# One tile of rows in three rounds fetched by SyncE, row by row, in place of a GpSimd gather

### What does this kernel compute?

```python
h_s = s @ lin1_ws * a * _inv(S_IN)
h_v = jnp.einsum('nci,cd->ndi', v, lin1_wv) * a[:, :, None] * _inv(V_IN)
hid = jax.nn.silu(edge_scalars @ fc_w1 * _inv(R))
w = hid @ fc_w2 * _inv(FC_HID)
w1, w2, w3, w4, w5 = jnp.split(w, [64, 128, 160, 192], axis=-1)
es = h_s[edge_src]
ev = h_v[edge_src]
m_s1 = w1 * es * e0
m_s2 = w4 * jnp.einsum('eci,ei->ec', ev, e1) * _inv(3)
m_v1 = (w2 * es)[:, :, None] * e1[:, None, :]
m_v2 = w3[:, :, None] * ev * e0[:, :, None]
m_v3 = w5[:, :, None] * jnp.cross(ev, e1[:, None, :]) * _inv(2)
...
agg_s = jax.ops.segment_sum(mid_s, edge_dst, num_segments=n) * inv_nn
agg_v = jax.ops.segment_sum(mid_v, edge_dst, num_segments=n) * inv_nn
...
x = _layernorm(x + layer(x))
```

### Which lines change?

SyncE fetches the last tile of the last quad of every third round, from round 6 on, 31 tiles in all. It loads the tile's 128 source indices into one partition (`listed`), reads them sixteen at a time into registers, and issues for each a DMA of one row of 640 bytes from `h_table` into a buffer `apart`, which has two slots of four tiles. The 128 DMAs of a tile are spread over three rounds, behind each round's node load and before its node store. Each slot has eight semaphores, one for sixteen rows. GpSimd gathers the other three tiles of that quad into the same buffer. SyncE's loop over rounds becomes a loop over six rounds with the fetches unrolled in it.

```diff
+BY_ROW = 3
+SPAN = 3
+SPECIALS = (ROUNDS - 4) // SPAN
+FETCH = 16
+FETCHES = P // FETCH
...
+def special(q):
+    I, u = q // RING, q % RING
+    return SPAN + 3 <= I < ROUNDS and (I - 3) % SPAN == 0 and u == RING - 1
...
+            nodes = [sp.alloc_register(f"node{j}") for j in range(FETCH)]
+
+            def load_list(n, v):
+                sp.dma_start(listed[0:1, v, :], io["src"][ds((n * SPAN + 3) * (RING * QT) + RING * QT - 1, 1), :]).then_inc(list_loaded[v], 16)
+
+            def fetch(k, v):
+                sp.load(nodes[:], listed[0:1, v, FETCH * k:FETCH * k + FETCH])
+                for j in range(FETCH):
+                    at = sp.snap(nodes[j], min_val=0, max_val=N - 1)
+                    r = FETCH * k + j
+                    sp.dma_start(apart[r:r + 1, v, BY_ROW, :], m.h[ds(at, 1), :]).then_inc(row_landed[v][k], 16)
...
+                if part is not None:
+                    for k in range(part * FETCHES // SPAN, (part + 1) * FETCHES // SPAN):
+                        fetch(k, v)
                 if storing and quads == RING:
                     node_store(R - 3, P, main)
...
+            def fetch_special(n, v, i, following):
+                sp.wait_ge(list_loaded[v], 16 * i + 16)
+                sp.sem_inc(loads_seen, 1)
+                sp.wait_ge(prod_ready, SPAN * RING * n + (4 - 2 * SPAN) * RING)
+                sp.sem_inc(loads_seen, 1)
+                for part in range(SPAN):
+                    round_of(SPAN * n + part + (3 - SPAN), RING, True, True, part, v)
+                if following:
+                    load_list(n + 2, v)
...
-                with sp.Fori(3, ROUNDS) as R:
+                with sp.Fori(0, (SPECIALS - 2) // 2) as i:
+                    fetch_special(2 * i + 1, 1, i, True)
+                    fetch_special(2 * i + 2, 0, i, True)
+                for n in range((SPECIALS - 2) // 2 * 2 + 1, SPECIALS + 1):
+                    fetch_special(n, n % 2, (n - 1) // 2, n + 2 <= SPECIALS)
+                for R in range(SPAN * SPECIALS + 3, ROUNDS):
                     round_of(R, RING, True, True)
...
+                to = apart[:, special_number(q) % 2, j, :] if special(q) else rows[:, u * QT + j, :]
                 nc.gpsimd.indirect_dma_start(
-                    out=rows[:, u * QT + j, :], out_offset=None, in_=m.h,
+                    out=to, out_offset=None, in_=m.h,
...
-                    for j in range(QT if q < QUADS - 1 else LAST_REAL):
+                    for j in range(LAST_REAL if q == QUADS - 1 else QT - special(q)):
...
-                dve.wait_ge(rows_loaded[u], 16 * (QT * I + tiles))
-                vec = rows[:, QT * u:QT * u + QT, :]
+                dve.wait_ge(rows_loaded[u], gathered[q])
+                if special(q):
+                    n = special_number(q)
+                    for k in range(FETCHES):
+                        dve.wait_ge(row_landed[n % 2][k], 16 * FETCH * ((n + 1) // 2))
+                    vec = apart[:, n % 2, :, :]
+                else:
+                    vec = rows[:, QT * u:QT * u + QT, :]
```

More of the change, by code:

```diff
@@ L440, in _, with special_number @@
             act.dma_start(m.h[done * P + P:N, :], hrow[0:LASTN, 0, 1, :]).then_inc(s_hout[0], 16)
+def special(q):
+    I, u = q // RING, q % RING
+    return SPAN + 3 <= I < ROUNDS and (I - 3) % SPAN == 0 and u == RING - 1
+def special_number(q):
+    return (q // RING - 3) // SPAN
 def edge_block(nc, io, m):
@@ L455, in edge_block @@
         rows = sb("rows", [P, RING * QT, F])
+        apart = sb("apart", [P, 2, QT, F])
+        listed = sb("listed", [1, 2, P], I32)
         prod = sb("prod", [P, PRING, QT, PW])
@@ L503, in edge_block @@
         rows_loaded = [sem(f"rows_loaded{u}") for u in range(RING)]
+        row_landed = [[sem(f"row_landed{v}{k}") for k in range(FETCHES)] for v in range(2)]
+        list_loaded = [sem(f"list_loaded{v}") for v in range(2)]
         pad_cleared = sem("pad_cleared")
@@ L547, in edge_block @@
         block = ctx.enter_context(nc.Block())
+        gathered = {}
+        counts = [0] * RING
+        for q in range(QUADS):
+            counts[q % RING] += 16 * (LAST_REAL if q == QUADS - 1 else QT - special(q))
+            gathered[q] = counts[q % RING]
         def weigh(out, w, vec, blocks, frm, axes, n):
@@ L634, in node_store, with round_of @@
                 sp.dma_start(io["out"][ds(k * P, width), :], bufs.yn[0:width, :]).then_inc(n_out, 16)
-            def round_of(R, quads, loading, storing):
+            nodes = [sp.alloc_register(f"node{j}") for j in range(FETCH)]
[7 more added lines that the diff above has]
+                    sp.dma_start(apart[r:r + 1, v, BY_ROW, :], m.h[ds(at, 1), :]).then_inc(row_landed[v][k], 16)
+            def round_of(R, quads, loading, storing, part=None, v=None):
                 if loading:
@@ L656, in _ @@
                 load_sources()
+                load_list(1, 1)
+                load_list(2, 0)
                 round_of(2, RING, True, False)
-                with sp.Fori(3, ROUNDS) as R:
+                with sp.Fori(0, (SPECIALS - 2) // 2) as i:
[4 more added lines that the diff above has]
+                for R in range(SPAN * SPECIALS + 3, ROUNDS):
                     round_of(R, RING, True, True)
@@ L1240 @@
         "x": x, "xT": xT, "xaT": xq[0:P], "aT": a.reshape(NBLK, P).T, "aP": strided(a[:, :whole]).reshape(CHUNKED, P).T, "xzT": xz.reshape(V, chunks, CB, P).transpose(2, 0, 1, 3).reshape(CB * V, chunks * P),
-        "srcT": src.reshape(TILES, P).T, "dstT": dst.reshape(TILES, P).T, "dst": dst.reshape(TILES, P),
+        "srcT": src.reshape(TILES, P).T, "src": src.reshape(TILES, P), "dstT": dst.reshape(TILES, P).T, "dst": dst.reshape(TILES, P),
         "tile_base": dst.reshape(TILES, P)[:, 0:1].T,
```

### What does the profiler show before the change?

How to read it: one execution, slowest core, us unless ns; L and a number is a source line. 1 busy time by engine, 2 the same in 40 slices (tenths; PEclk the granted TensorE clock), 3 DMA queues, 4 the chain that set the end, 5 groups by cost and what they waited for, 6 DMA issues and landing times.

```text
span 4773.3 us, 64588 instructions
## 1 busy us (share of the span) xinstructions
PE 3998.8 (84%) x18658; PEld 1611.5 (34%) x18658; DVE 2423.7 (51%) x7622; ACT 1984.8 (42%) x5178; POOL 2967.8 (62%) x3160
## 2 busy tenths in 40 slices
PE   8888888888888888888888888888888888888887
PEld 5233333333333333333333333333333333333333
DVE  5455555555545555455555554555455555555554
ACT  3344444444444444444444444434344444444444
POOL 3666666666666666666666666666666666666664
PEclk9999999999999999989999999999899899999999
DMA  6533333333333333434343333333334333333333
GB/s 218 147 105 102 105 102 106 102 104 102 106 101 106 103 106 102 108 97 106 102 108 102 105 101 106 103 99 102 102 101 106 100 105 103 106 102 103 102 106 84
DMA packets 384977, 510.60 MB, mean 107 GB/s; under 512 B 69792, under 2 KB 264348, under 8 KB 384256
## 3 DMA queue, kind: packets, MB, share of 16 engines
q0 software_dynamic: 150768, 256.60, 22.0%
q10 hardware_dynamic: 164378, 180.74, 12.2%
q1 hardware_dynamic: 69494, 69.27, 5.2%
HBM read 426.28 MB, written 80.06 MB: 106 GB/s over the span
## 4 chain that ended last, share of the span: by engine, by line
another core or an unknown queue 31%; PE 30%; ACT 18%; issue 13%; ACTq 6%; SPq 0%; DMA 0%; DVE 0%; DVEq 0%
ACT aggsb L762 11%; PE pst_e L1064 8%; PE psg L1077 6%; PE psg L1075 6%; PE psw L1056 5%; ACTq L781 5%; ACT tsum L786 3%; PE psx L1100 3%; PE psx L1048 1%; ACTq L769 1%; ACT L807 1%; ACT hid L752 1%; ACT rstd L807 0%; ACT L752 0%
## 5 line engine op out<-in xcount | busy, mean ns | idle before, releaser
L713 POOL DMA_INDIRECT rows<-h_table,src_cols x3125 | 2953.4, 945 | 1766.8 <-issue 894.2
L559 DVE TENSOR_TENSOR prod<-psw,rows 128x384 f32<-128x384 f32 (+2 forms) x3128 | 1210.2, 449 | 1616.6 <-remote 1161.4
L1075 PE MATMUL psg<-tsum,shifts 128*64 128x320 f32 x3126 | 1114.2, 483 | 618.1 <-ACT tsum L786 511.9
L1056 PE MATMUL psw<-fc,hid 128*128 128x448 f32 x3128 | 1431.9, 581 | 5.8 <-ACT hid L752 1.0
L762 ACT ACTIVATE aggsb<-psg 32x160 f32<-32x160 f32 x3128 | 917.0, 293 | 1032.8 <-remote 842.7
L1077 PE MATMUL psg<-tsum,shifts 128*64 128x288 f32 x3126 | 1018.0, 452 | 0.0
L1056 PEld LDWEIGHTS psw<-fc,hid 128*128 128x128 f32 x3128 | 554.9, 198 | 981.7 <-issue 873.9
L1064 PE MATMUL pst_e<-prod,sel 128*32 128x448 f32 x6256 | 845.1, 616 | 2.8 <-issue 2.8
L1075 PEld LDWEIGHTS psg<-tsum,shifts 128*64 128x64 f32 x3126 | 385.3, 143 | 1083.9 <-ACT tsum L786 820.3
L786 ACT ACTIVATE tsum<-pst_e 128x448 f32<-128x448 f32 x782 | 424.8, 543 | 397.1 <-remote 209.6
L1048 PE MATMUL psx<-es,fc 128*128 128x512 f32 x782 | 414.1, 611 | 133.6 <-ACT turned L791 95.2
(11 more groups left out here) (151 smaller groups left out, 1510.1 us busy)
## 6 DMA issues: line engine op xcount, KB each, us to landing
es<-in_esP ACTq DMA_DIRECT2D x391, 256.0 KB
agg_table<-aggsb ACTq DMA_DIRECT2D x782, 80.0 KB
rows<-h_table,src_cols POOLq DMA_INDIRECT x3125
nag<-agg_table SPq DMA_DIRECT2D x96, 320.0 KB
h_table<-hrow ACTq DMA_DIRECT2D x24, 320.0 KB, 3.9
nxr<-in_x SPq DMA_DIRECT2D x96, 80.0 KB
out<-yn SPq DMA_DIRECT2D x95, 80.0 KB
xa<-in_xaT SPq DMA_DIRECT2D x24, 256.0 KB, 4.1
```

Source lines behind the costliest of these rows:

```text
L559: return nc.vector.tensor_tensor(out, w_part, ev, ALU.mult)
L713: nc.gpsimd.indirect_dma_start(out=rows[:, u * QT + j, :], out_offset=None, in_=m.h, in_offset=bass.IndirectOffsetOnAxis(ap=m.src[:, t:t + ...
L1056: ins = nc.tensor.matmul(psw[b][:, 2 * c:2 * c + 2, 0:WN], hid[:, at:at + P], m.fc2[:].rearrange("p (t w) -> p t w", t=2)[:, :, 0:WN], sta ...
L1075: nc.tensor.matmul(psg[0:2 * W, 0:2 * AW].rearrange("p (s c) -> p s c", s=2), shifts[:, q % PRING, h, 0:2, :], low, start=(h == 0), stop=( ...
```

### How fast was the old version?

| | |
|---|---|
| Time, median of 3 runs | 4763.24 us (4757.76 to 4767.65) |
| The profiled execution's own time | 4775.11 us |
| Its span in the trace | 4773.3 us |
| TensorE busy | 3998.8 us (84%) |
| GpSimd busy | 2967.8 us (62%) |
| VectorE busy | 2423.7 us (51%) |
| ScalarE busy | 1984.8 us (42%) |
| DMA moved | 510.60 MB in 384,977 packets, 107 GB/s |
| Granted TensorE clock, mean | 0.94 of full speed |

### Faster or slower?

Run time went up by 10.3%.

The kernel takes 5254.33 us (median of 8 runs, 5240.95 to 5265.46) where the kernel before took 4763.02 us (8 runs) beside it: a ratio of 1.1029, with a 95% interval of 1.1009 to 1.1048. That is 491 us slower.

What follows compares the result with a forecast made beforehand. The prediction took GpSimd's gathers and pauses to bound the kernel: 4763.2 us less 38.6 us for 31 gathers is 4724.6 us, plus 2 us for tighter TensorE waits, so 4727 us, range 4715 to 4775.

Steps and rivals of the forecast that it cites:

- GpSimd sets the pace, and a gather left out is 1.245 us off the path: GpSimd's gathers: one every 1.245 us without slack, so 31 fewer take 38.6 us off the path that sets the end.
- The pause behind eight gathers stays: GpSimd's wait of about 2.1 us after every eight gathers, 872.5 us over 389 waits, was taken to remain.
- One-row transfers cost SyncE 0.6 to 0.9 us, so they fit: SyncE's 128 one-row transfers in each three rounds fit into 143 us, less its present transfers, if one costs under 0.95 us.
- The slow outcome that the prediction feared: On SyncE, 1.42 us a one-row transfer, 182 us in each 143 us, about 6600 us in all; slower had chance 0.23.
- The fetch adds nothing on the path, as it is early and SyncE has time: SyncE's fetch of each list runs over a round ahead of its use, so landing time is hidden.
- VectorE's eight further waits are free: VectorE's eight more waits in 24 quads were to fall into its idle half.
- TensorE, 84% busy, can go along: TensorE, 84% busy, follows the rows and can take eight tiles a little sooner; 2 us were added for tighter waits.

### Why was the prediction wrong?

The prediction was 4727 us, 38.6 us faster; the kernel took 5254 us, 491 us slower.

- *GpSimd sets the pace, and a gather left out is 1.245 us off the path.* Right. With the 31 gathers left out and nothing fetched the kernel took 4728 us against 4770 us beside it, 41.7 us less. And with the fetches there, leaving the gathers out still brought some 28 to 35 us (5289 us with all gathers, 5254 us without the 31).
- *The pause behind eight gathers stays.* This held without the fetches (860.1 us of pauses in all, 872.5 before) and failed with them: 1413.3 us. The growth of 540.8 us less the 38.6 us gained is 502 us, and the profiled span grew by 503 us. That is where all the time went.
- *One-row transfers cost SyncE 0.6 to 0.9 us, so they fit.* Right, 0.79 us each, and SyncE waits for others between its fetches. The slow outcome that the prediction feared, 1.42 us a transfer, SyncE too slow and 6600 us in all, was not what happened.
- *The fetch adds nothing on the path, as it is early and SyncE has time.* This is the step that failed. It priced the transfers by SyncE's own time and by their landing, and took it that an engine that nobody waits for costs nobody anything. The main cause of the 491 us is the issue of 3968 one-row transfers by SyncE, each with register instructions for its address: with the same packets and bytes (77,492 packets, 71.84 MB on the queue) in 248 transfers of fixed addresses the kernel took 4730 us, and with all transfers but without their register work 4878 us. GpSimd's bursts of gathers start 13.69 us apart on average where SyncE issues such transfers, 11.88 us where it issues none and 11.94 us in the kernel before; that difference over 289 bursts is the whole loss. Those issues and instructions hold up the loop of TensorE, ScalarE and VectorE: ScalarE's copy of the tile sums waited 1303.9 us for releases without a name and 209.6 us before, and GpSimd, which starts a pair of quads only when all quads up to the third last before it are summed, waits in turn.
- *VectorE's eight further waits are free.* They were: they stand in the kernel that fetched sixteen rows a transfer and took 4730 us.
- *TensorE, 84% busy, can go along.* It could when nothing was fetched. With the fetches, its share fell to 78% and its granted clock to 0.907 of full speed. In a stretch of 31 us with fetches the mean clock was 0.83, a mixture of the levels 1.2 and 2.4 GHz, and TensorE stood idle for 9 of them; in the 24 us behind it without fetches it was 1.00 (2.4 GHz throughout), with 1.1 us idle. Its matmuls took 142 us more busy time; how much of that lies on the path was not measured, so the slower clock may be a part of the loss.

What isn't settled is through what SyncE's instructions reach TensorE's signals. Shown is that many issues and many instructions between them cost more together than their sum (150 us and 37 us alone, 374 us together), that the loss doesn't come from bytes or packets, and that SyncE is slow at the same times: one burst of gathers ran from 2564.46 to 2574.15. In its first two us SyncE issued 5 one-row transfers in 1.89 us, then 5 in 8.59 us (with one load of sixteen registers between them), and from 2575.99, in the pause and the next burst's start at 2579.57, 13 in 5.27 us. The timeline of SyncE's queue, these three stretches:

```profile
2564.60 1.89 SPq L674 DMA_DIRECT2D apart<-h_table  x5
```

```profile
2566.68 8.59 SPq L674 DMA_DIRECT2D apart<-h_table  x5
```

```profile
2575.99 5.27 SPq L674 DMA_DIRECT2D apart<-h_table  x13
```

A path that SyncE's and GpSimd's work share with TensorE's signals would explain all of this, but that is argued and not shown. SyncE's longer program also had to be loaded (322 packets on the instruction queue, 187 before); with register work alone and with fixed addresses alone there were 259 and 261, and these lost 37 and 150 us, so that count alone doesn't set the loss. The Trainium skill, "DMA: Bandwidth & Descriptors", section "Why a DMA increments its semaphore by 16 and not by 1", has a further suspect: a transfer that can't be split runs on one DMA engine, and the issuing sequencer writes the other 15 steps of the semaphore itself. The trace agrees with the first half (3968 one-row transfers added two packets each to the queue, 77,492 against 69,556 with nothing fetched, so one for the row and one for the semaphore); no run here took those steps away.

### What carries over to other kernels?

Work moved to an idle engine is not free because that engine has time: count its instructions and issues, and look for what they do to the waits of the engines that do set the pace. One issue for many rows is cheap (248 issues: 2 us), thousands of issues for one row each are not (3968: 150 us, with the register work of their addresses 526 us). Where the signals of one engine are already late during another's bursts, as TensorE's are here during GpSimd's gathers, a third engine's traffic can add to that; run the new work alone, unused, before building on it.

### What did the runs show of the hardware that was not expected?

- SyncE's pace changes with GpSimd's. Over the whole trace of the change a one-row transfer starts 0.42 us behind the one before (median, register loads left out) in the first two us of a burst of gathers and in the pause behind it, and 1.4 us from 3 us behind the burst's start to its end. With fixed addresses and no register work it is 0.29 us, and 0.7 us from 5 us behind the start to the end. The few SyncE transfers of before, 0.79 to 2.13 us apart, may have been paced by this and not by their 64 to 128 rows; no run here tells.
- A waiter can start over 6 us behind the recorded end of the matmul that it waits for. It was so before too, for shorter times. ScalarE and TensorE, timeline of the kernel before:

```profile
2399.82 0.27 PE L1085 MATMUL psx<-ident,nag 128*128 128x128 f32 x1
...
2405.70 0.60 ACT L791 ACTIVATE turned<-psx 128x512 f32<-128x512 f32 x1 [5.16 <-remote]
2405.95 1.55 DVE L559 TENSOR_TENSOR prod<-psw,rows 128x384 f32<-128x384 f32 x4 [0.32 <-PE psw L1056]
2406.13 0.94 POOL L713 DMA_INDIRECT rows<-h_table,src_cols  x1 [2.17 <-remote]
```

  Three engines are released within 0.43 us (2405.70 to 2406.13), the first of them 5.6 us behind the recorded end of its matmul (2400.09). So even the 2.1 us pause behind eight gathers, which the prediction took for fixed, may be a wait for TensorE's signals; no run here tells.
